# Causal attention on eight cores: value products of two key tiles at a time, row maxima over 1024 columns with the mask added by VectorE

## The diff under test

Values of two key tiles are taken in one stretch (the last four tiles together), with the denominators of the pair before; those of a group's last two pairs come at the first value stretch of the next group. Maximum rounds have up to 1024 columns, in a ring of two buffers of two PSUM banks; there are 24 rounds in a group, where there were 40. The causal mask of a round is no longer a matmul: VectorE adds it from SBUF in the instruction that takes the maximum. The steps at which values are taken get four times the rate of rounds.

```diff
-ROUND_TILES = CH // P
-RING_BUFS = 4
+ROUND_TILES = 2 * CH // P
+RING_BUFS = 2
...
-DEN_LAG = 8
-TAIL_RATE = 1.0
+VALUE_RATE = 4.0
...
+VALUE_TILES = [(0, 1), (2, 3), (4, 5), (6, 7), (8, 9), (10, 11), (12, 13, 14, 15)]
+VALUE_STEP = [LAST_STEP[tiles[-1]] + PV_LAG for tiles in VALUE_TILES]
+LATE_PAIRS = (PAIRS - 2, PAIRS - 1)
+DEN_READ = NS + VALUE_STEP[0] + 1
...
-    rates = [TAIL_RATE if (s - SHIFT_LEAD) % NS > LAST_STEP[TAIL_TILE] else 1.0 for s in range(NS)]
+    at_value = [step % NS for step in VALUE_STEP]
+    rates = [VALUE_RATE if (s - SHIFT_LEAD) % NS in at_value else 1.0 for s in range(NS)]
...
-        mask = small("mask", [P, 2, P], BF16)
+        mask = small("mask", [P, P], BF16)
...
-        s_max = ps[:, 4:8, :]
+        s_max = ps[:, 4:8, :].rearrange("p (r b) n -> p r (b n)", r=RING_BUFS)
...
+                        nc.vector.memset(mask_wide[:, 0:(ROUND_TILES - 1) * P], 0.0).then_inc(mask_filled, 1)
+                        nc.vector.tensor_copy(mask_wide[:, (ROUND_TILES - 1) * P:], mask_f[:, 0, :]).then_inc(mask_filled, 1)
...
                 def maximum(r):
                     _, _, g, j = RING[r]
                     u, t0, t1 = ROUNDS[j]
+                    width = (t1 - t0) * P
+                    found = maxp[:, g % 2, u, t0 // ROUND_TILES:t0 // ROUND_TILES + 1]
                     dve.wait_ge(max_scores, r + 1)
-                    nc.vector.tensor_reduce(maxp[:, g % 2, u, t0 // ROUND_TILES:t0 // ROUND_TILES + 1],
-                                            s_max[:, r % RING_BUFS, 0:(t1 - t0) * P], AX.X, ALU.max).then_inc(max_taken, 1)
+                    if t1 == u + 1:
+                        if r >= 2:
+                            dve.wait_ge(max_taken, r - 1)
+                        nc.vector.tensor_tensor_reduce(masked[:, r % 2, 0:width], s_max[:, r % RING_BUFS, 0:width], mask_wide[:, ROUND_TILES * P - width:],
+                                                       1.0, LEAST, ALU.add, ALU.max, found).then_inc(max_taken, 1)
+                    else:
+                        nc.vector.tensor_reduce(found, s_max[:, r % RING_BUFS, 0:width], AX.X, ALU.max).then_inc(max_taken, 1)
...
-                    ins = nc.tensor.matmul(s_max[:, r % RING_BUFS, 0:(t1 - t0) * P], qst[i][0:3 * D, u, :],
-                                           kst[i][0:3 * D, t0 * P:t1 * P], start=True, stop=t1 <= u)
-                    if t1 == u + 1:
-                        end = (t1 - t0) * P
-                        ins = nc.tensor.matmul(s_max[:, r % RING_BUFS, end - P:end], ident_b[:, :], mask[:, 0, :], start=False, stop=True)
+                    for t in range(t0, t1, TT):
+                        end = min(t + TT, t1)
+                        ins = nc.tensor.matmul(s_max[:, r % RING_BUFS, (t - t0) * P:(end - t0) * P], qst[i][0:3 * D, u, :],
+                                               kst[i][0:3 * D, t * P:end * P], start=True, stop=True)
                     ins.then_inc(max_scores, 1)
...
-                    for k in range(NT):
-                        at_step = n - LAST_STEP[k] - PV_LAG
-                        if at_step >= 0 and at_step % NS == 0 and at_step // NS < HKV:
-                            products(at_step // NS, k)
-                    for j in range(PAIRS):
-                        at_step = n - LAST_STEP[2 * j + 1] - DEN_LAG
-                        if at_step >= 0 and at_step % NS == 0 and at_step // NS < HKV:
-                            denominators(at_step // NS, j)
+                    for i, tiles in enumerate(VALUE_TILES):
+                        g, at_step = divmod(n - VALUE_STEP[i], NS)
+                        if at_step == 0 and 0 <= g < HKV:
+                            if i:
+                                denominators(g, i - 1)
+                            elif g:
+                                for j in LATE_PAIRS:
+                                    denominators(g - 1, j)
+                            for k in tiles:
+                                products(g, k)
...
+                    if n == LATE_PAIRS_STEP:
+                        for j in LATE_PAIRS:
+                            denominators(HKV - 1, j)
```

More of the change, by code:

```diff
@@ L141 @@
 OUTPUT_AFTER = 4
-TAIL_TILE = 8
 ROUND_COST = 120
 O_READ = LAST_STEP[-1] + PV_LAG + 1
-DEN_READ = LAST_STEP[-1] + DEN_LAG + 1
+VALUE_TILES = [(0, 1), (2, 3), (4, 5), (6, 7), (8, 9), (10, 11), (12, 13, 14, 15)]
+VALUE_STEP = [LAST_STEP[tiles[-1]] + PV_LAG for tiles in VALUE_TILES]
+LATE_PAIRS = (PAIRS - 2, PAIRS - 1)
+DEN_READ = NS + VALUE_STEP[0] + 1
 INVERT = [DEN_READ + 1 + 2 * i for i in range(PIECES_INV)]
 O_SPLIT = NS + LAST_STEP[OUTPUT_AFTER] + OUTPUT_LAG
-END = ALL_STEPS + DEN_LAG
+END = ALL_STEPS + PV_LAG + 3
 def max_schedule():
     total = sum((t1 - t0) * P + ROUND_COST for _, t0, t1 in ROUNDS)
-    rates = [TAIL_RATE if (s - SHIFT_LEAD) % NS > LAST_STEP[TAIL_TILE] else 1.0 for s in range(NS)]
+    at_value = [step % NS for step in VALUE_STEP]
+    rates = [VALUE_RATE if (s - SHIFT_LEAD) % NS in at_value else 1.0 for s in range(NS)]
     reach = [sum(rates[:s + 1]) / sum(rates) for s in range(NS)]
@@ L195 @@
 assert FILL_STEP + len(WO_FILL) <= END
+LATE_PAIRS_STEP = FILL_STEP + 1
 WO_LATE = [(5, (0, 1)), (6, (0, 1)), (7, (0,)), (7, (1,))] + [(k, (2,)) for k in range(3, KB)]
@@ L279, in program @@
         ot = at(144, "ot", [P, 2, KB, TOWN], F32R)
+        mask_wide = at(56, "mask_wide", [P, ROUND_TILES * P])
+        masked = at(60, "masked", [P, 2, ROUND_TILES * P], BF16)
         o_raw = at(176, "o_raw", [P, CH])
@@ L379, in program @@
         mask_done = sem("mask_done")
+        mask_filled = sem("mask_filled")
         ones_done = sem("ones_done")
@@ L596, in load_piece_g @@
                     sp.dma_start(stage_g[i % F_STAGE][:, :], src).then_inc(fstage_in[i % F_STAGE], 16)
-                sp.wait_ge(max_scores, LAST_USE[HKV - 1] + 1)
+                sp.wait_ge(max_taken, LAST_USE[HKV - 1] + 1)
                 for i in range(F_STAGE):
@@ L1016, in _ @@
                         dve.wait_ge(mask_in, 16)
-                        nc.vector.tensor_copy(mask[:, :, :], mask_f[:, :, :]).then_inc(mask_done, 1)
+                        nc.vector.tensor_copy(mask[:, :], mask_f[:, 1, :]).then_inc(mask_done, 1)
+                        dve.wait_ge(acc_done, first_unit(1))
+                        nc.vector.memset(mask_wide[:, 0:(ROUND_TILES - 1) * P], 0.0).then_inc(mask_filled, 1)
+                        nc.vector.tensor_copy(mask_wide[:, (ROUND_TILES - 1) * P:], mask_f[:, 0, :]).then_inc(mask_filled, 1)
                     if n == NKV:
@@ L1047, in _ @@
                 dve.wait_ge(const_done, 6)
+                dve.wait_ge(mask_filled, 2)
                 def maximum(r):
@@ L1365, in scores @@
                     if u0 == k:
-                        ins = nc.tensor.matmul(s_exp[:, n % 2, 0:P], ident_b[:, :], mask[:, 1, :], start=False, stop=True)
+                        ins = nc.tensor.matmul(s_exp[:, n % 2, 0:P], ident_b[:, :], mask[:, :], start=False, stop=True)
                     ins.then_inc(scores_ready, 1)
```

## What the kernel has to compute

```python
mod = (_silu(L0_c) @ L0_wmod).reshape(L0_c.shape[0], 6, 1, -1)
h = _layernorm(x, axis=-1) * (1 + ca) + sa
# inside the attention; X = h, G = 4 query heads share a key/value head
Q = apply_rope((X @ Wq).reshape(Bs, Ts, H, dh))
K = apply_rope((X @ Wk).reshape(Bs, Ts, Hkv, dh))
V = (X @ Wv).reshape(Bs, Ts, Hkv, dh)
scores = jnp.einsum('bkgtd,bksd->bkgts', Qh, Kh) / jnp.sqrt(jnp.float32(dh))
scores = jnp.where(causal[None, None, None], scores, -jnp.inf)
attn = jax.nn.softmax(scores, axis=-1)
out = jnp.einsum('bkgts,bksd->bkgtd', attn, Vh)
...
x = x + ga * (out @ Wo)
h = _layernorm(x, axis=-1) * (1 + cb) + sb
x = x + gb * _L0_ffn_ref(h, ...)
```

## Where the time went without the edit

| what | before |
|---|---|
| time, median of 2 runs | 731.68 us (729.27 to 734.09) |
| time of the profiled execution | 727.45 us |
| its span, slowest core (core 7) | 725.7 us; cores 711.9 to 725.7 |
| TensorE matmuls busy | 644.2 us, 89% |
| VectorE busy | 409.7 us, 56% |
| ScalarE busy | 283.7 us, 39% |
| GpSimd busy | 266.0 us, 37% |
| row maxima on VectorE (L1053) | 181.9 us, 320 instructions |
| maximum rounds on TensorE (L1337) | 126.7 us, 320 instructions |
| scores on TensorE (L1363) | 138.2 us, 320 instructions |
| exponentials on ScalarE (L861) | 162.4 us, 320 instructions |

### Its profile

How to read it: one execution, slowest core, us unless ns; L and a number is a source line. 1 busy time by engine, 2 the same in 40 slices (tenths; PEclk the granted TensorE clock), 3 DMA queues, 4 the chain that set the end, 5 groups by cost and what they waited for, 6 DMA issues and landing times.

```text
span 725.7 us, 11023 instructions; the slowest of 8 cores (711.9 to 725.7 us)
## 1 busy us (share of the span) xinstructions
PE 644.2 (89%) x4380; PEld 415.5 (57%) x4380; DVE 409.7 (56%) x753; ACT 283.7 (39%) x528; POOL 266.0 (37%) x157
## 2 busy tenths in 40 slices
PE   0698599669989798899999999999999899979997
PEld 0366477547768676435454545454544456857875
DVE  4326953543526278556767676767674550657442
ACT  1134144051333300355555555656555444243220
POOL 1016624220312240253646556474646444241000
PEclk9899799988999899899999999999999899989999
DMA  8979478945858447202212130404000431750001
GB/s 243 273 216 310 165 186 228 259 128 164 239 168 247 98 110 125 44 1 38 51 28 63 22 68 10 80 4 87 2 1 9 133 110 27 240 154 1 30 35 53
DMA packets 102182, 80.72 MB, mean 111 GB/s; under 512 B 58257, under 2 KB 89361, under 8 KB 101458
## 3 DMA queue, kind: packets, MB, share of 16 engines
q1 hardware_dynamic: 102130, 80.01, 41.1%
HBM read 69.37 MB, written 10.49 MB: 110 GB/s over the span
## 4 chain that ended last, share of the span: by engine, by line
PE 60%; DMA 16%; DVE 11%; SPq 4%; POOL 3%; issue 3%; ACT 2%; DVEq 0%; POOLq 0%
PE ps L1363 14%; PE ps L1377 10%; DMA stage<-in_wmod 9%; PE ps L1337 9%; PE ps L1554 8%; PE ps L1303 5%; PE ps L1388 4%; PE ps L1411 3%; DMA rope<-in_rope 2%; SPq L511 2%; DMA stage_g<-in_wT 2%; DVE stats L944 2%; DMA x<-in_x 2%; PE ps L1263 2%; PE ps L1282 2%
## 5 line engine op out<-in xcount | busy, mean ns | idle before, releaser
L1053 DVE TENSOR_REDUCE maxp<-ps 128x1 f32<-128x512 f32 (+2 forms) x320 | 181.9, 604 | 84.5 <-PE ps L1337 56.1
L861 ACT ACTIVATE probs<-ps 128x512 f32<-128x512 f32 (+1 forms) x320 | 162.4, 533 | 148.4 <-PE ps L1366 74.8
L723 POOL TENSOR_TENSOR probs<-probs,probs 128x1920 f32<-128x1920 f32 (+3 forms) x64 | 152.4, 2387 | 150.5 <-ACT probs L861 142.0
L1363 PE MATMUL ps<-qst,kst 98*128 98x512 f32 (+1 forms) x320 | 138.2, 439 | 5.1 <-DMA qst<-shift_row 2.6
L1337 PE MATMUL ps<-kst,qst 96*128 96x512 f32 (+2 forms) x320 | 126.7, 411 | 2.3 <-DMA kst<-k_scratch 1.1
L1363 PEld LDWEIGHTS ps<-qst,kst 98*128 98x128 f32 x320 | 61.2, 192 | 81.8 <-ACT probs L861 54.1
L1377 PE MATMUL ps<-probs,v 128*32 128x512 f32 (+15 forms) x1024 | 85.9, 408 | 0.0
L1337 PEld LDWEIGHTS ps<-kst,qst 96*128 96x128 f32 x320 | 62.9, 197 | 8.6 <-DVE maxp L1053 6.7
L1263 PE MATMUL ps<-stage,silu 128*32 128x256 f32 x384 | 30.1, 438 | 38.0 <-DMA stage<-in_wmod 37.9
L1320 PE MATMUL ps<-wv,hT 128*128 128x256 f32 x384 | 54.8, 298 | 5.0 <-DVE xcos L979 3.8
L658 POOL TENSOR_TENSOR hT<-hf,hT 128x512 fp32r<-128x512 f32 x20 | 25.6, 1278 | 85.1 <-ACT hT L762 85.1
(11 more groups left out here) (119 smaller groups left out, 732.0 us busy)
## 6 DMA issues: line engine op xcount, KB each, us to landing
stage<-in_wmod SPq DMA_DIRECT2D x24, 1024.0 KB, 12.5
x<-in_x SPq DMA_DIRECT2D x8, 1024.0 KB, 8.4
qst<-q_scratch SPq DMA_DIRECT2D x96, 64.0 KB, 3.3
kst<-k_scratch SPq DMA_DIRECT2D x21, 256.0 KB, 5.1
stage<-in_wq SPq DMA_DIRECT2D x4, 1024.0 KB, 11.9
q_scratch<-qhl SPq DMA_DIRECT2D x8, 512.0 KB, 4.7
k_scratch<-qhl SPq DMA_DIRECT2D x8, 512.0 KB, 4.4
stage_g<-in_wo SPq DMA_DIRECT2D x8, 512.0 KB, 3.7
```

The costliest lines, as they stand in the source:

```text
L723: nc.gpsimd.tensor_tensor(both, both, probs[second % PB][:, 2 * j + 1:NT, :, :], ALU.add).then_inc(pair_added, 1)
L861: nc.scalar.activation(probs[tile % PB][:, u0:u1, :, :].rearrange("p u h r -> p (u h r)"), s_exp[:, n % 2, 0:(u1 - u0) * P], ACT.Exp, scal ...
L1053: nc.vector.tensor_reduce(maxp[:, g % 2, u, t0 // ROUND_TILES:t0 // ROUND_TILES + 1], s_max[:, r % RING_BUFS, 0:(t1 - t0) * P], AX.X, ALU. ...
L1363: ins = nc.tensor.matmul(s_exp[:, n % 2, 0:(u1 - u0) * P], kst[i][0:3 * D + 2, k * P:(k + 1) * P], qst[i][0:3 * D + 2, u0:u1, :], start=Tr ...
```

## Measured

New time over old: 1.0139, so slower.

The changed kernel takes 739.41 us (median of 27 runs, 729.38 to 750.69); the kernel before takes 733.91 us beside it (26 runs, 719.46 to 750.03). The ratio is 1.0139, with a 95% interval of 1.0088 to 1.0189: slower by 1.4%, where 707 us was forecast. In some executions the cores of one die run at a lower clock whatever the kernel; ratios leave these out, and where too few runs remain for a ratio, the traces are compared instead.

The account below looks back on a forecast made before the run. TensorE was taken to set the pace in the attention: 1.6 us of masks and 2.3 us of turns make 3.9 us a group, 31 us over eight, less a fifth, 25 us. Forecast 707 us, range 692 to 724.

Parts of the forecast that it names:

- a fifth of the gain: Attention: share of the 31 us taken back for a near-full VectorE and a ScalarE idle in long value stretches, leaving 25 us.
- the bursts: Attention: maximum rounds that come in bursts, 1.2 us of VectorE for each wide round, with only two buffers ahead.
- The turns between full-width and narrow matmuls: Attention, TensorE: at least 16 value stretches become 7, each with a fixed 0.25 us; 2.3 us saved in a group.
- The mask matmuls: Attention, TensorE: 16 shed in a group at an estimated 0.10 us each, of 0.36 us between round and scores; 1.6 us.
- A stretch of 34 us: Attention: taken as about one group, with TensorE busy for all but 0.02 us, VectorE 24 us, ScalarE 19 us.
- The 26 us put on VectorE: Attention: VectorE's work in a changed group of 30 us, with the reciprocals, after 16 fewer instructions save some 2 us; near full.
- TensorE's fullness: Attention: TensorE's matmuls cover all but 0.02 us of 34 us, so what it sheds comes off the end.
- full clock: Attention: TensorE's matmuls run at full clock in the 34 us stretch; no loss of clock was counted.
- The ring of two wide buffers: Attention: only two buffers ahead of VectorE; with the masked maximum at half rate TensorE waits for the ring, 755 us.
- The masked maximum: Attention, VectorE: costs like the plain 0.683 us for 512 columns; rival: half rate, over 36 us a group, 755 us.

## Review

### Why the prediction was wrong

- **Main cause.** The prediction let ScalarE fall idle in the long value stretches and gave back a fifth of the gain for it and for VectorE together, as an engine with slack. That step failed, and the kernel came out 1.4% slower where 25 us less was forecast. In the attention stage (from the first to the last start of the scores, 316.4 us before and 320.5 us changed) TensorE idles 20.0 us for ScalarE in the changed kernel, against 2.9 us before, because values in twos and maximum rounds gathered around them leave ScalarE 2 us at a time without scores, with only two banks of them ahead, and leave TensorE nothing to do while ScalarE catches up. With half of the exponentials' columns left out the changed kernel's attention stage fell from 319.5 to 297.7 us, and the stage of the kernel before only from 316.4 to 308.7 us.
- **Where it comes from.** The gathering of the maximum rounds at the value stretches is what turned a small gain in the stage into a loss. With the rounds spread evenly and all else as changed, the stage took 310.2 us, 9 us less than with the gathering and 6 us less than before; TensorE's wait for ScalarE fell from 20.0 to 13.6 us. The prediction spoke of the bursts only as a load on VectorE; VectorE was not what filled up in this stage. The even rounds had been TensorE's filler while it waited for ScalarE.
- **The terms of the gain were too large, and don't add.** The turns between full-width and narrow matmuls were put at 0.25 us each, 18 us in all; with the values alone in twos the stage fell by 6.6 us, about 0.11 us for each of 96 turns. The mask matmuls were put at 0.10 us, 13 us in all; with the mask alone moved the stage fell by 7.7 us, 0.06 us each. The prediction's own rows had the mask smaller: the matmul starts at 403.39 us and the next scores at 403.43 us, 0.04 us behind it; of the 0.36 us that the prediction started from, 0.32 us are the round ahead of it. Singly the two give 14 us, not 31, and both at once, with wide rounds spread evenly, 6 us. TensorE's waits for ScalarE, 13.6 us there against 6.7 us with the values alone and 3.0 us with the mask alone, go most of the way to that difference.
- **A group was mis-sized.** A stretch of 34 us was taken for a group. The first and last starts of the scores give 39.6 us. The 26 us put on VectorE in a group do not follow from its 24 us less 2 us either; in the changed kernel it was busy for 156.5 of 250 us, 25 us of a group of 40 us, and not near full. TensorE's fullness was read rightly, but a fully covered TensorE hid how much of its cover was shed work and how much was filler.
- **The clock.** The forecast kept TensorE at full clock. It held 0.99 to 1.00 from 310 to 560 us before, when TensorE was uncovered for 0.5 to 4.8 us; with its many short waits for ScalarE the changed kernel was granted 0.97 to 0.99. On the mean of the cores it spent 18.8 us of the attention stage at 1.2 GHz, 12.8 us before: at most some 3 us of time.
- **The ring of two wide buffers.** The prediction looked for its cost in the attention. It lies ahead of it, in the first group's rounds: 7.0 us of waits for VectorE where 0.2 us stood before (slowest cores), 18.8 us at 1.2 GHz where it was 4.7 us (means of the cores), and the stretch from the first maximum round to the first scores 36.2 us long, 32.8 us before. With the maximum part of the change alone, spread evenly, it took 36.3 us; with the mask alone moved, in a ring of four, 32.5 us. The prediction had no term for this stretch, and its cost is nearly that of the attention stage's own 4.1 us.
- **What held.** The masked maximum costs VectorE what the plain one does: 1,219 ns against 1,218 ns at 1024 columns, and 82 ns for the accumulator. The Trainium skill says that an operation which also writes out its accumulator is two instructions ("VectorE: DVE Perf Modes", "Two Vector instructions with no wait between them"); the trace shows the second as 128 reads of 82 ns, 10.6 us in all, off the path.

The sum in place of the forecast's, as means of the cores: attention stage +4.1 us, first maximum round to first scores +3.4 us, what lies ahead of that -1.0 us, the rest -1.9 us, some +4.5 us together, against a measured ratio of 1.4% (10 us). The profiled executions are single ones; the runs with ratios carry the verdict, the traces its parts, and about half of the 10 us is in no part named here.

Two things stay open. Why the kernel before gained 8 us from half the exponentials, when TensorE's own waits for ScalarE fell only from 2.9 to 1.3 us, was not told apart; nor was all of the changed kernel's 22 us, of which 9.4 us are such waits and at most 6 us the clock. In the kernel before the weight loads of the scores wait for ScalarE as well, 51.2 us on core 7 from 300 to 600 us, and how much of that hides under running matmuls the trace does not say. A third bank for scores was not tried, since the ring needs the other banks.

### What to carry to other kernels

An engine covered to 100% by busy time may be waiting under the cover: work that stands between two steps of a chain (scores, exponential, scores) is also what fills the chain's latency. Before batching narrow work or gathering filler, lay the stretch without new input beside the buffers of the engine fed by it: here two banks, 1.2 us of ScalarE's work, against stretches of 1.8 us and more. And price each shed item alone, then together; two savings from one engine add only until the next engine sets the pace.

### What was not expected of the hardware

- The clock: on four cores of the changed kernel TensorE had 65 or 66 gaps from 310 to 560 us, none longer than 0.7 us, 16.0 to 17.3 us together, and the clock fell to 1.2 GHz two or three times on each, for a mean of 0.98 to 0.99. It does not fall with such gaps every time: with the rounds spread evenly one core had 52 gaps, 15.5 us together, and kept 1.00.
- A matmul of 128 columns in bfloat16 shows as 230 ns in the trace and cost the attention stage about 0.06 us apiece, near the 0.04 us from its start to that of the next matmul; a turn between full-width and 32-column matmuls cost about 0.11 us.
